# Score matmuls of paired heads: from 64 contraction rows to 128, over key tiles with zeros

## The chip, the cores and the metric

The kernel runs on the eight cores of one Trainium2 chip. Each core takes one of four sequences and one half of its positions; no core speaks to another. The metric is the time on the device, in microseconds (us), of the slowest core; lower is better. TensorE (PE in the profile, PEld its weight loads) multiplies matrices, VectorE is DVE, ScalarE is ACT, GpSimd is POOL, and SyncE (SP) issues the transfers.

## The reference

Two decoder layers over `x` (4 x 512 x 512), each with attention, cross attention or a scan over a context, and a feed-forward network. What matters here is the second layer's attention, with 16 heads, a part of 128 features and a rotary part of 64 features that all heads share on the key's side:

```python
cq = _ln(x @ Wq_down.T, q_ln_g, q_ln_b)
q = (cq @ Wq_up.T + bq_up).reshape(B, T, H, DN + DR).transpose(0, 2, 1, 3)
q_nope, q_rope = (q[..., :DN], q[..., DN:])
q_rope = _rope(q_rope, cos, sin)
kv = x @ Wkv_down.T
c_kv = _ln(kv[..., :KVL], kv_ln_g, kv_ln_b)
k_rope = _rope(kv[..., KVL:], cos, sin)
kvu = (c_kv @ Wkv_up.T + bkv_up).reshape(B, T, H, DN + DV).transpose(0, 2, 1, 3)
k_nope, v = (kvu[..., :DN], kvu[..., DN:])
...
scores = jnp.einsum('bhqd,bhkd->bhqk', q_full, k_full) / float(np.sqrt(DN + DR))
attn = jax.nn.softmax(scores, axis=-1)
out = jnp.einsum('bhqk,bhkd->bhqd', attn, v)
```

Here H = 16, DN = DV = 128, DR = 64, T = 512. `q_full` and `k_full` are the two parts joined; the key's rotary part `k_rope` is one tensor of 64 features for all heads.

## The kernel before

The stages run one after the other, each in a block of its own that all engines leave together: the context, the first layer's attention, its feed-forward network, then `stage_latent1` (line 1906) with `latent_down` and `latent_heads`, and `stage_last`. Products that need more accuracy than one pass gives are split: an operand is kept as a high part and a low part (what the high part leaves over, `lo_part`, line 112), and `mm3` (lines 106 to 108) adds three matmuls: high x high, high x low, low x high.

`latent_down` (from line 1172) projects the normalised `x` down to the latents `g.cq` and `g.ckv` and to the rotary key. The key is transposed so that its 64 features stand on partitions 0 to 63 and once more on 64 to 127. ScalarE copies the high part of both into `g.kr` (line 1266) and of the lower half into `g.kr_below` (line 1267). VectorE then overwrites the lower half of `g.kr` with the low part (in its list after `multiply(1)`, waiting on `kr_hi`). So `g.kr` holds the key's high part on partitions 0 to 63 and its low part below, and `g.kr_below` holds the high part on 64 to 127.

`latent_heads` (from line 1434) goes through 8 pairs of heads `r`, and in each pair through the heads `u` = 0, 1 and through four tiles `q` of 128 query positions. Every engine has one written list of instructions and works it off in order; semaphores hold the lists together. TensorE's list for one (r, u, q) is: four transposes of this head's probabilities (L1873), the scores of the NEXT head for the same q (`scores`), then for u = 0 the output projection of the pair before (`project`, three or six matmuls through `mm3`, tile `pair_o`), then a product that prepares the next pair (`fill`, tile `pair_g`: `qr`, `kn`, `qn` with 3 or 9 matmuls of 512 columns). After the four q come eight matmuls probabilities x v (L1896), and for u = 1 two v products (`behind`), each of six matmuls of 256 columns. A `fill` waits until its bank of PSUM has been read, by VectorE's low part (L1723) or by ScalarE.

One score is five matmuls of 512 columns into one bank `pair_s`: three of `mm3` over the 128 features (L106 to L108), one of 128 rows over `qr1` and `g.kr` (L1844: the query's rotary high part, held twice, times the key's high and low parts), and one over `qr2` (L1846). `qr2` holds the low parts of the rotary queries of both heads of the pair: head 0 on partitions 0 to 63, head 1 on 64 to 127. L1846 therefore contracts over 64 rows, `lanes`, with `g.kr` for head 0 and `g.kr_below` for head 1. It signals `s_ps`.

VectorE's list for one (r, u, q): the maximum over the next head's score (L1728, waits for `s_ps`), for u = 0 the addition of the projection into `X` (L1741), one step of a scan of 512 time steps (L1746; the scan of the next part of the layer is woven into this loop, 64 steps in all), the reciprocal of the softmax's sum (L1732) and for head 0 the scaling (L1735), then low parts (L1723). In u = 0 it also has the rotary work for the next pair (L1702, L1706, L1709). ScalarE has the exponentials (L1626), copies of the transposed probabilities (L1655), the scan's decays (L1622), high parts (L1611, L1616, L1614, L1424) and the output's bias (L1688). GpSimd has the scan's products (L1564, L1584, L1586) and low parts of weights.

Of the kernel before, what the change touches and what calls it, by code (L numbers as in the profile page):

```python
# [17 lines left out]
F32 = mybir.dt.float32  # L18
F32R = mybir.dt.float32r
# [6 lines left out]
P = 128  # L26
NB = 4
NT = 512
# [28 lines left out]
H1, DN, DR, DV, QL, KVL = 16, 128, 64, 128, 384, 128  # L57
# [1114 lines left out]
def latent_down(nc, g, s):  # L1172
    with ExitStack() as ctx:
# [7 lines left out]
        NCH = KQ + 1  # L1181
# [15 lines left out]
        up = [ps(f"down_t{k}", [P, NT]) for k in range(2)] + tp + cp[0:1]  # L1197
# [4 lines left out]
        cols = lambda t: slice(t * P, (t + 1) * P)  # L1202
# [8 lines left out]
        with nc.Block() as block:  # L1211
# [11 lines left out]
            @block.scalar  # L1223
            def _(act):
                def normalise(t):
                    act.activation(xn[:, t], g.X[:, t], ACT.Identity, bias=d.nmr[:, t:t + 1], scale=d.rstd[:, t:t + 1]).then_inc(s["norm"], 1)

                def x_hi(t):
                    act.wait_ge(s["xt"], t + 1)
                    act.copy(xt[:, 0, :, cols(t)], turned(t)).then_inc(s["hi"], 1)  # L1230

                normalise(0)
                normalise(1)
                act.wait_ge(d.s["w_load"], 16)
                for k in range(KD):
                    act.copy(wpart(0, k), wraw[:, k * QK:(k + 1) * QK]).then_inc(s["w_hi"], 1)
                    if k == 1:
                        x_hi(0)
                normalise(2)
                normalise(3)  # L1240
                for t in range(1, NP):
                    x_hi(t)

                act.wait_ge(g.s["c_load"], 48)
                act.activation(g.a_all[:], g.a_all[:], ACT.Exp).then_inc(g.s["a_exp"], 1)
                for t in range(NP):
                    act.wait_ge(s["d_ps"], t + 1)
                    act.copy(down[:, t, 0:QL], cp[t % 2][:, 0:QL])
                    act.copy(down[:, t, QL:], kp[t % 2][:, 0:QK - QL]).then_inc(s["d_in"], 1)
                    if t < KQ:  # L1250
                        pair_hi(act, g, "q", 0, t)
                    if t == KQ - 1:
                        pair_hi(act, g, "kv", 0, 0)
                        pair_hi(act, g, "o", 0, 0)

                def scale(c, half, out, done):
                    act.wait_ge(s["t_ps"], NCH * half + c + 1)
                    act.activation(out, turned_latent(c, half), ACT.Identity, bias=offset[c], scale=gain[c]).then_inc(done, 1)


                act.wait_ge(s["gb"], 1)
                for c in range(NCH):
                    scale(c, 0, scaled[:, 0, c], s["t_mul0"])
                    scale(c, 0, latent(c, 0, 0), s["t_hi0"])
                act.wait_ge(s["kr_ps"], 1)
                act.copy(g.kr[:], up[NCH][:]).then_inc(s["kr_hi"], 1)
                act.copy(g.kr_below[DR:], up[NCH][DR:]).then_inc(s["kr_hi"], 1)

                for c in range(KQ):
                    act.wait_ge(s["t_mul1"], c + 1)  # L1270
                    act.copy(latent(c, 0, 1), scaled[:, 1, c]).then_inc(s["t_hi1"], 1)
                    if c == 0:
                        scale(KQ, 1, scaled[:, 1, KQ], s["kv_mul1"])
                        scale(KQ, 1, latent(KQ, 0, 1), s["kv_hi1"])
# [17 lines left out]
            @block.vector  # L1292
            def _(dve):
                def x_lo(t):
                    dve.wait_ge(s["hi"], t + 1)
                    lo_part(dve, xt[:, 1, :, cols(t)], turned(t), xt[:, 0, :, cols(t)]).then_inc(s["lo"], 1)

                def key(t):

                    a, half = down[:, t, QL + KVL:], DR // 2  # L1300
                    dve.tensor_tensor(kr[:, t, 0], a, table[:, 0, t], ALU.mult).then_inc(s["kr"], 1)
                    dve.tensor_tensor(kr2[:, t, 0:half], a[:, half:], table[:, 1, t, 0:half], ALU.mult).then_inc(s["kr"], 1)
                    dve.tensor_tensor(kr2[:, t, half:], a[:, 0:half], table[:, 1, t, half:], ALU.mult).then_inc(s["kr"], 1)
                    dve.wait_ge(s["kr"], 5 * t + 3)
                    dve.tensor_tensor(kr[:, t, 0], kr[:, t, 0], kr2[:, t], ALU.add).then_inc(s["kr"], 1)
                    dve.wait_ge(s["kr"], 5 * t + 4)
                    dve.tensor_copy(kr[:, t, 1], kr[:, t, 0]).then_inc(s["kr"], 1)

                for k in range(KD // 2):
                    dve.wait_ge(s["w_hi"], k + 1)  # L1310
                    lo_part(dve, wpart(1, k), wraw[:, k * QK:(k + 1) * QK], wpart(0, k)).then_inc(s["w_lo_a"], 1)

                dve.wait_ge(s["load"], 32)
                dve.tensor_scalar(gb[:, 0:2 * KQ], gb[:, 0:2 * KQ], SCALE1, None, ALU.mult).then_inc(s["gb"], 1)
                for t in range(NP):
                    x_lo(t)
                dve.wait_ge(g.s["a_exp"], 1)
                dve.tensor_scalar(g.a_all[:], g.a_all[:], -1.0, None, ALU.mult).then_inc(g.s["consts"], 1)
                dve.tensor_scalar(g.bias[:, :, 0:3], g.bias[:, :, 0:3], SCALE1, None, ALU.mult).then_inc(g.s["consts"], 1)

                for t in range(NP):
                    dve.wait_ge(s["d_in"], t + 1)
                    parts = (down[:, t, 0:QL], down[:, t, QL:QL + KVL])
                    for n, part in enumerate(parts):
                        last = dve.bn_stats(stats[:, 2 * t + n, :], part)
                    last.then_inc(s["stats"], 1)
                    dve.wait_ge(s["stats"], t + 1)
                    for n in range(2):
                        last = dve.bn_aggr(mv[:, 2 * t + n, :], stats[:, 2 * t + n, :])
                    last.then_inc(s["var"], 1)  # L1330
                    key(t)
                    dve.wait_ge(s["rstd"], t + 1)
                    for n, part in enumerate(parts):
                        k = 2 * t + n
                        dve.tensor_scalar(part, part, mv[:, k, 0:1], rstd[:, k:k + 1], ALU.subtract, ALU.mult).then_inc(s["norm2"], 1)


                def multiply(c):
                    dve.wait_ge(s["t_ps"], NCH + c + 1)
                    dve.tensor_scalar(scaled[:, 1, c], turned_latent(c, 1), gain[c], offset[c], ALU.mult, ALU.add).then_inc(s["t_mul1"], 1)  # L1340

                def low(c):
                    if c < KQ:
                        dve.wait_ge(s["t_hi1"], c + 1)
                    else:
                        dve.wait_ge(s["kv_mul1"], 1)
                        dve.wait_ge(s["kv_hi1"], 1)
                    lo_part(dve, latent(c, 1, 1), scaled[:, 1, c], latent(c, 0, 1)).then_inc(s["t_lo"], 1)

                dve.wait_ge(s["gb"], 1)  # L1350
                multiply(0)
                multiply(1)

                dve.wait_ge(s["kr_hi"], 2)
                below = slice(DR, 2 * DR)
                lo_part(dve, g.kr[below], up[NCH][below], g.kr[below]).then_inc(s["kr_lo"], 1)
                low(0)
                for c in range(2, KQ):
                    multiply(c)
                    low(c - 1)  # L1360
                for c in range(KQ - 1, NCH):
                    low(c)
# [71 lines left out]
def latent_heads(nc, g, s):  # L1434
    with ExitStack() as ctx:
# [15 lines left out]
        qr2 = sb("pair_qr2", [P, 2, NT], F32R)  # L1451
# [10 lines left out]
        sc = [ps(f"pair_s{k}", [P, NT]) for k in range(2)]  # L1462
# [49 lines left out]
        with nc.Block() as block:  # L1512
# [292 lines left out]
            def _(pe):  # L1805
# [28 lines left out]
                def scores(r, u, q):  # L1834
# [5 lines left out]
                    if n >= 2:  # L1840
                        pe.wait_ge(s["exp"], n - 1)
                    cols = slice(q * P, (q + 1) * P)
                    mm3(pe, sc[q % 2][:], [qn[:, u, h, cols] for h in range(2)], [kn[:, u, h] for h in range(2)], True, False)
                    pe.matmul(sc[q % 2][:], qr1[:, r % 2, u, cols], g.kr[:], start=False, stop=False)  # L1844
                    lanes = slice(u * DR, (u + 1) * DR)
                    pe.matmul(sc[q % 2][:], qr2[lanes, r % 2, cols], (g.kr_below if u else g.kr)[lanes], start=False,  # L1846
                              stop=True).then_inc(s["s_ps"], 1)

                def project(r, tok, out, heads=range(U)):
                    if tok == 0:  # L1850
# [11 lines left out]
                for q in range(NP):  # L1862
                    scores(0, 0, q)
# [42 lines left out]
def stage_latent1(nc, g, down):  # L1906
    with ExitStack() as ctx:
        sb, ps, sems = tensors(nc, ctx)
# [8 lines left out]
        g.cq = sb("latent_cq", [P, 2, KQ, NT], F32R)  # L1917
        g.ckv = sb("latent_ckv", [P, 2, NT], F32R)

        g.kr, g.kr_below = sb("latent_kr", [P, NT], F32R), sb("latent_kr_below", [P, NT], F32R)  # L1920
        latent_down(nc, g, s1)
        down.close()
        latent_heads(nc, g, g.s)
# [397 lines left out]
```

## Time and profile before

| | |
|---|---|
| median of 3 runs | 786.49 us (782.34 to 801.95) |
| the profiled execution | 786.88 us |
| its span, slowest core (core 3) | 785.1 us |
| spans of the eight cores | 774.2 to 785.1 us |
| PE busy in the span | 631.7 us (80%) |
| DVE busy | 572.6 us (73%) |
| ACT busy | 409.9 us (52%) |
| POOL busy | 440.8 us (56%) |
| `latent_down`, `latent_heads` | about 358 to 392 us, 392 to 747 us |

A line of a timeline gives the start and the length in us, the engine, the line of the kernel, the operation, output and inputs with their sizes, and in brackets how long the engine had been idle and what ended that. Matmuls are pipelined: the next one starts before the modelled end of the one before, so the distance between starts is the real step. The granted clock is TensorE's, as a share of 2.4 GHz: 1.00 is 2.4, 0.50 is 1.2 GHz. Rows are of core 3 where no core is named.

### The profile page before, as it was taken

How to read it: one execution, taken by the hardware profiler on the slowest of the kernel's cores; microseconds unless marked ns; L12 is line 12 of the kernel's file. 1: busy time of each engine (PE TensorE's matmuls, PEld its weight loads, DVE VectorE, ACT ScalarE, POOL GpSimd, SP SyncE). 2: the span in 40 equal slices, each digit the busy share in tenths (PEclk: the TensorE clock that was granted, in tenths of full speed). 3: DMA queues.
4: the chain of work that ended last, by engine and by line, in shares of the span. 5: the costliest groups of instructions: out<-in, count | busy, mean ns of one | idle time of the engine just before them, and what ended most of it. 6: DMA issues, size and time to landing. Idle time of an engine off the chain costs nothing. (4 is left out here: it accounts for less than half of the span.)

```text
span 785.1 us, 8287 instructions; the slowest of 8 cores (774.2 to 785.1 us)
## 1 busy us (share of the span) xinstructions
PE 631.7 (80%) x2610; PEld 459.6 (59%) x2610; DVE 572.6 (73%) x849; ACT 409.9 (52%) x731; POOL 440.8 (56%) x382
## 2 busy tenths in 40 slices
PE   4357688557959999985669899999999998998545
PEld 3237577436748878865555565666666565765322
DVE  4993866523999898983834869687778778786666
ACT  4566655346535343415534756565665757575322
POOL 0330755312695474502513988887887978788610
PEclk9757999776867878877876999999999999999859
DMA  9303224245763535224054323233232330300050
GB/s 260 108 8 118 74 56 130 74 127 169 240 206 92 176 124 153 79 75 114 1 104 75 89 59 77 67 79 73 68 78 73 73 78 21 86 27 17 0 221 27
DMA packets 33738, 74.15 MB, mean 94 GB/s; under 512 B 5744, under 2 KB 10992, under 8 KB 33184
## 3 DMA queue, kind: packets, MB, share of 16 engines
q1 hardware_dynamic: 33696, 73.63, 33.7%
q8 instruction: 21, 0.34, 0.2%
q14 instruction: 21, 0.17, 0.1%
HBM read 62.41 MB, written 4.92 MB: 86 GB/s over the span
## 5 line engine op out<-in xcount | busy, mean ns | idle before, releaser
L1746 DVE TENSOR_TENSOR_SCAN scan_state<-scan_da,scan_state 128x512 f32<-128x512 f32 x64 | 104.6, 1635 | 18.9 <-POOL scan_state L1564 12.3
L1564 POOL TENSOR_TENSOR scan_state<-scan_u,scan_rows_b 128x512 f32<-128x512 f32 x64 | 91.4, 1429 | 0.0
L1584 POOL TENSOR_TENSOR scan_state<-scan_state,scan_rows_c 128x256 f32<-128x256 f32 x64 | 54.5, 852 | 61.2 <-DVE scan_state L1746 61.2
L1586 POOL TENSOR_TENSOR scan_y<-scan_y,scan_state 128x256 f32<-128x256 f32 x64 | 69.1, 1080 | 5.0
L112 POOL TENSOR_TENSOR ffn_wgu<-down_raw,ffn_wgu 128x1024 fp32r<-128x1024 f32 x14 | 38.3, 2736 | 56.3 <-ACT ffn_wgu L960 56.3
L1728 DVE TENSOR_REDUCE pair_nmax<-pair_s 128x1 f32<-128x512 f32 x64 | 43.6, 681 | 35.0 <-PE pair_s L1846 35.0
L1896 PE MATMUL pair_o<-pair_pt,pair_v 128*128 128x512 f32 x128 | 57.7, 594 | 0.1
L1626 ACT ACTIVATE pair_probs<-pair_s,pair_nmax 128x512 f32<-128x512 f32 x64 | 44.0, 688 | 15.2 <-DVE pair_nmax L1728 15.2
L1622 ACT ACTIVATE scan_da<-scan_dt,scan_a_all 128x512 f32<-128x512 f32 x64 | 46.6, 730 | 1.1 <-DVE scan_state L1746 1.1
L1655 ACT COPY pair_pt<-pair_t 128x512 f32<-128x512 f32 x64 | 37.7, 588 | 12.0 <-PE pair_t L1873 12.0
L106 PE MATMUL pair_s<-pair_kn,pair_qn 128*128 128x512 f32 x64 | 32.7, 511 | 11.3 <-DVE pair_qn L1723 9.7
L1873 PE MATMUL pair_t<-ident,pair_probs 128*128 128x128 f32 x256 | 40.9, 284 | 0.0
L106 PE MATMUL ffn_g<-ffn_xt,ffn_wgu 128*128 128x512 f32 x64 | 30.1, 470 | 13.5 <-DVE ffn_h L1110 12.0
L112 POOL TENSOR_TENSOR pair_w<-pair_raw_q,pair_w 128x384 fp32r<-128x384 f32 x24 | 28.9, 1207 | 18.8 <-ACT pair_w L1424 18.8
L1873 PEld LDWEIGHTS pair_t<-ident,pair_probs 128*128 128x128 f32 x256 | 31.7, 145 | 13.3 <-issue 8.9
L1896 PEld LDWEIGHTS pair_o<-pair_pt,pair_v 128*128 128x128 f32 x128 | 24.1, 189 | 25.2 <-issue 23.0
L1631 ACT ACTIVATE pair_probs<-pair_probs,pair_prec 128x512 f32<-128x512 f32 x32 | 23.0, 723 | 28.7 <-DVE pair_prec L1732 28.7
L610 POOL TENSOR_TENSOR att_prod<-att_q,att_kv 128x512 f32<-128x512 f32 x16 | 20.3, 1289 | 25.1 <-ACT att_kv L536 18.3
L106 PE MATMUL pair_g<-latent_cq,pair_w 128*128 128x512 f32 x72 | 30.5, 423 | 4.4 <-PEq L81 3.6
L112 POOL TENSOR_TENSOR ffn_wd<-ffn_draw,ffn_wd 128x512 fp32r<-128x512 f32 x16 | 26.2, 1636 | 10.8 <-ACT ffn_wd L967 10.8
L106 PE MATMUL ffn_o<-ffn_wd,ffn_hh 128*128 128x512 f32 x64 | 28.1, 439 | 3.0 <-DVE ffn_hh L112 3.0
L1093 DVE TENSOR_SCALAR ternary_quant<-ternary_raw 128x704 bf16<-128x704 f32 x24 | 29.4, 1227 | 0.8
(364 smaller groups left out, 2037.3 us busy)
## 6 DMA issues: line engine op xcount, KB each, us to landing
down_raw<-in_ffn_w SPq DMA_DIRECT2D x24, 352.0 KB, 3.2
ternary_raw<-in_ffn_w SPq DMA_DIRECT2D x24, 352.0 KB, 4.4
down_raw<-in_ffn_w SPq DMA_DIRECT2D x16, 512.0 KB, 5.0
pair_raw_q<-in_pair_w SPq DMA_DIRECT2D x8, 576.0 KB, 3.8
wq_dram<-ternary_quant SPq DMA_DIRECT2D x24, 176.0 KB, 2.2
wq<-wq_dram SPq DMA_DIRECT2D x3, 1408.0 KB, 9.9
ffn_draw<-in_ffn_w SPq DMA_DIRECT2D x16, 256.0 KB, 4.2
pair_raw_o<-in_pair_w SPq DMA_DIRECT2D x8, 512.0 KB, 4.7
```

Source lines behind the costliest of these rows:

```text
L106: pe.matmul(out, a[0], b[0], start=start, stop=False)
L112: return engine.tensor_tensor(out, full, hi.bitcast(F32), ALU.subtract)
L1564: pool.tensor_tensor(st[:, m % 3], g.u[:, ct], rows_b[:, n % NROW], ALU.mult).then_inc(s["dbu"], 1)
L1584: pool.tensor_tensor(own, own, rows_c[:, n % NROW], ALU.mult).then_inc(s["z"], 1)
L1586: pool.tensor_tensor(g.y[:, ct], g.y[:, ct], own, ALU.add).then_inc(s["y"], 1)
L1622: act.activation(da[:, n % 2], g.dt[:, n % CT], ACT.Exp, scale=a_all[:, n % CT, n // CT:n // CT + 1]).then_inc(s["da"], 1)
L1626: act.activation(pr_[:, q], sc[q % 2][:], ACT.Exp, bias=nmax[:, q:q + 1], accum_out=psum_[:, q:q + 1]).then_inc(s["exp"], 1)
L1655: act.copy(pt[:, :, q * P:(q + 1) * P], tb[q % 2][:].rearrange("p (k q) -> p k q", k=NP)).then_inc(s["pt_in"], 1)
L1728: dve.tensor_reduce(nmax[:, q:q + 1], sc[q % 2][:], AX_X, ALU.max, negate=True).then_inc(s["nmax"], 1)
L1746: dve.tensor_tensor_scan(st[:, n % 3], da[:, n % 2], st[:, n % 3], 0.0, ALU.mult, ALU.add).then_inc(s["scan"], 1)
L1873: turned = pe.transpose(tb[q % 2][:, k * P:(k + 1) * P], pr_[:, q, k * P:(k + 1) * P], g.ident[:])
L1896: done = pe.matmul(ob[0][:], v[:, k, u * DV:(u + 1) * DV], pt[:, k], start=k == 0, stop=k == NP - 1)
```

## The change

The last matmul of every score contracts over all 128 rows. Its stationary operand becomes the whole `qr2` tile, with both heads' low parts, and its moving operand one of two new tiles, `g.kr_of[u]`: the key's high part on the 64 partitions of head u, zeros on the other 64. `g.kr_below` goes. ScalarE makes one more copy of 64 rows, VectorE fills two halves with zeros at the head of its list in `latent_down`, and its later wait is for three copies instead of two.

```diff
@@ latent_down, ScalarE
                 act.copy(g.kr[:], up[NCH][:]).then_inc(s["kr_hi"], 1)
-                act.copy(g.kr_below[DR:], up[NCH][DR:]).then_inc(s["kr_hi"], 1)
+                act.copy(g.kr_of[0][0:DR], up[NCH][0:DR]).then_inc(s["kr_hi"], 1)
+                act.copy(g.kr_of[1][DR:], up[NCH][DR:]).then_inc(s["kr_hi"], 1)
@@ latent_down, VectorE
+                dve.memset(g.kr_of[0][DR:].bitcast(F32), 0.0)
+                dve.memset(g.kr_of[1][0:DR].bitcast(F32), 0.0)
                 for k in range(KD // 2):
                     dve.wait_ge(s["w_hi"], k + 1)
...
-                dve.wait_ge(s["kr_hi"], 2)
+                dve.wait_ge(s["kr_hi"], 3)
                 below = slice(DR, 2 * DR)
                 lo_part(dve, g.kr[below], up[NCH][below], g.kr[below]).then_inc(s["kr_lo"], 1)
@@ latent_heads, TensorE, scores
                     pe.matmul(sc[q % 2][:], qr1[:, r % 2, u, cols], g.kr[:], start=False, stop=False)
-                    lanes = slice(u * DR, (u + 1) * DR)
-                    pe.matmul(sc[q % 2][:], qr2[lanes, r % 2, cols], (g.kr_below if u else g.kr)[lanes], start=False,
-                              stop=True).then_inc(s["s_ps"], 1)
+                    pe.matmul(sc[q % 2][:], qr2[:, r % 2, cols], g.kr_of[u][:], start=False, stop=True).then_inc(s["s_ps"], 1)
@@ stage_latent1
-        g.kr, g.kr_below = sb("latent_kr", [P, NT], F32R), sb("latent_kr_below", [P, NT], F32R)
+        g.kr = sb("latent_kr", [P, NT], F32R)
+
+        g.kr_of = [sb(f"latent_kr_of{u}", [P, NT], F32R) for u in range(2)]
```

## Rows read from the trace of the kernel before

**Rows 1.** One stretch: its us; PE, PEld, DVE, ACT, POOL busy; granted clock; DMA.

```profile
593.00:630.00 37.00, 34.10 (x141) 22.53 (x140) 30.57 (x41) 23.89 (x48) 31.19 (x28) 1.00 0.34 78
```

**Rows 2.** Who TensorE waited for, 445 to 720 us (total us, times, longest).

```profile
PE pair_g L106 <- DVE pair_qn L1723: 8.0, 6, 1.4
PE pair_s L106 <- DVE pair_qn L1723: 7.6, 5, 1.5
```

**Rows 3.** Instructions on the score tile by form (ns min/median/max).

```profile
L1844 PE MATMUL pair_s<-latent_kr,pair_qr x64: 387/397/628, 413.5 to 716.3; 128*128 128x512 f32 x64
...
L1846 PE MATMUL pair_s<-latent_kr,pair_qr x32: 492/493/792, 414.0 to 696.7; 64*128 64x512 f32 x32
```

**Rows 4.** TensorE's timeline across one score, 570.5 to 571.9 us (start, length).

```profile
570.53 0.40 PE L108 MATMUL pair_s<-pair_kn,pair_qn 128*128 128x512 f32 x1
570.76 0.40 PE L1844 MATMUL pair_s<-latent_kr,pair_qr 128*128 128x512 f32 x1
571.09 0.49 PE L1846 MATMUL pair_s<-latent_kr,pair_qr 64*128 64x512 f32 x1
571.51 0.50 PE L106 MATMUL pair_g<-latent_ckv,pair_w 128*128 128x512 f32 x1
571.85 0.40 PE L107 MATMUL pair_g<-latent_ckv,pair_w 128*128 128x512 f32 x1
```

**Rows 5.** TensorE's timeline, the stalls and two 64-row matmuls between, 568 to 625 us.

```profile
568.02 0.50 PE L106 MATMUL pair_s<-pair_kn,pair_qn 128*128 128x512 f32 x1 [1.53 <-DVE pair_qn L1723]
...
584.00 0.38 PE L106 MATMUL pair_g<-pair_w,latent_ckv 128*128 128x256 f32 x1 [1.36 <-DVE pair_qn L1723]
...
586.28 0.50 PE L1846 MATMUL pair_s<-latent_kr_below,pair_qr 64*128 64x512 f32 x1
...
591.76 0.49 PE L1846 MATMUL pair_s<-latent_kr_below,pair_qr 64*128 64x512 f32 x1
...
624.88 0.39 PE L106 MATMUL pair_g<-pair_w,latent_ckv 128*128 128x256 f32 x1 [1.36 <-DVE pair_qn L1723]
```

**Rows 6.** VectorE's timeline, 589 to 618 us.

```profile
589.01 1.22 DVE L1746 TENSOR_TENSOR_SCAN scan_state<-scan_da,scan_state 128x512 f32<-128x512 f32 x1
592.29 0.69 DVE L1728 TENSOR_REDUCE pair_nmax<-pair_s 128x1 f32<-128x512 f32 x1 [2.07 <-PE pair_s L1846]
593.88 0.69 DVE L1741 TENSOR_TENSOR X<-X,pair_o 128x512 f32<-128x512 f32 x1 [0.89 <-PE pair_o L108]
594.48 2.18 DVE L1746 TENSOR_TENSOR_SCAN scan_state<-scan_da,scan_state 128x512 f32<-128x512 f32 x1
...
608.12 0.73 DVE L1723 SCALAR_TENSOR_TENSOR pair_qn<-pair_g,pair_bias,pair_qn 128x512 fp32r<-128x512 f32 x1
...
617.99 1.68 DVE L1746 TENSOR_TENSOR_SCAN scan_state<-scan_da,scan_state 128x512 f32<-128x512 f32 x1 [0.97 <-POOL scan_state L1564]
```

**Rows 7.** VectorE's timeline, at the start of the head loop.

```profile
429.73 0.69 DVE L1728 TENSOR_REDUCE pair_nmax<-pair_s 128x1 f32<-128x512 f32 x1 [2.26 <-PE pair_s L1846]
```

**Rows 8.** VectorE's timeline, in the last pair.

```profile
719.90 1.67 DVE L1746 TENSOR_TENSOR_SCAN scan_state<-scan_da,scan_state 128x512 f32<-128x512 f32 x1 [0.51 <-POOL scan_state L1564]
```

**Rows 9.** Where the added copy and the added fills of zeros go, 360 to 389 us.

```profile
360.92 1.43 DVE L112 TENSOR_TENSOR down_w<-down_raw,down_w 128x576 fp32r<-128x576 f32 x2 [3.48 <-ACT down_w L1236]
...
386.90 0.58 ACT L1267 CAST latent_kr_below<-down_c 64x512 fp32r<-64x512 f32 x1
388.43 0.41 ACT L1271 CAST latent_cq<-down_scaled 128x256 fp32r<-128x256 f32 x1 [0.95 <-DVE down_scaled L1340]
```

**Rows 10.** Core 7, TensorE's timeline around a fall of the clock.

```profile
481.60 0.50 PE L106 MATMUL pair_s<-pair_kn,pair_qn 128*128 128x512 f32 x1 [1.53 <-DVE pair_qn L1723]
...
485.91 0.77 PE L1846 MATMUL pair_s<-latent_kr,pair_qr 64*128 64x512 f32 x1
486.61 0.50 PE L106 MATMUL pair_g<-latent_ckv,pair_w 128*128 128x512 f32 x1
...
522.68 0.50 PE L106 MATMUL pair_s<-pair_kn,pair_qn 128*128 128x512 f32 x1 [1.55 <-DVE pair_qn L1723]
```

## The prediction

> **What bounds the kernel now.** Read first the stretches by stage, then who waited for whom, then the timelines of TensorE and VectorE over one pair of heads. The change touches `latent_down` (358 to 392 us) for three small instructions and `latent_heads` (from 392 to 747 us) for 64 matmuls, all of them between 414 and 717 us, so the head loop decides. In a stretch of it TensorE looks full: 34.1 of 37 us, at the full granted clock, beside VectorE 30.6 and GpSimd 31.2 [rows 1]. That invites "TensorE is the bound". The waits say otherwise: TensorE stands still twice in a pair, each time until VectorE has written a low part of `pair_qn` [rows 2]. An engine that waits for another at two places of every turn is not the bound at those places; what it saves just before them only makes the wait longer.
>
> So I follow one turn, which takes 624.88 - 584.00 = 40.9 us [rows 5]. Stall A ends at 584.00, before the second v product. From there TensorE has no wait, and VectorE waits for it: 2.07 us for the second score's last matmul, then 0.89 us for the project behind it, at 593.88 [rows 6]. From 594.48 VectorE runs without an idle place through scans, rotary work, maxima and additions up to the low part that starts at 608.12 and ends at 608.85 [rows 6]; one turn behind 568.02, TensorE's stall B ends there [rows 5]. After B the chain is VectorE and GpSimd: the scan at 617.99 waited 0.97 us for GpSimd [rows 6], and the next stall A ends at 624.88 behind VectorE again. Of 40.9 us only the stretch from 584.0 to 593.9, about 10 us, is TensorE's. It holds two of the turn's eight scores, whose 64-row matmuls are at 586.28 and 591.76 [rows 5].
>
> **What one 64-row matmul costs.** The median of the 64-row matmul L1846 is 493 ns against 397 ns for the 128-row L1844 with the same 512 columns [rows 3]. Starts say more than lengths, since matmuls overlap. From L108 to L1844 is 0.23 us, the ordinary step. From L1844 to L1846 0.33, from L1846 to the next product 0.42, and from that to its second matmul 0.34: 571.85 - 570.76 = 1.09 us for three steps that elsewhere take 0.70 [rows 4]. So going to 64 rows and back costs 0.39 us, about 0.2 of it before the score is signalled (571.58, where a 128-row one would start at 570.99 and end at 571.39) and the rest behind it.
>
> The rows show 0.39 us round each narrow matmul and none round wide ones. The Trainium skill, "TensorEngine Tiling (Array Packing)", Key Properties, says that changing the tiling mode drains TensorE; by that the whole 0.39 goes, and the trace agrees. But "TensorE: Matmul & The Clock Gate", Why this matters for your kernels, says of small contractions that a single 32-row matmul takes the time of a 128-row one; by that alone the edit gives nothing on TensorE and the time stays, a rival below. The 493 against 397 ns speak for the first.
>
> **The change, part by part.**
> - The 64 matmuls: all have 128 rows afterwards, the same column count, the same accumulation. No operand comes from a new producer within the loop, and no wait is added there. I take the 0.39 us as gone in all of them, 25 us of TensorE time. Bounds of one: 0 (the price is not the width's) and 0.39.
> - On the path, in six turns whose stall A is followed by such a stretch: two scores, 2 x 0.39 = 0.78 us each, 4.7 us. Bounds: 0, and 8 x 0.39 = 3.1 us a turn were all of them on the path. I take 0.78, from the row nearest to the question, VectorE's two waits for TensorE [rows 6].
> - At the start of the loop TensorE leads until the maximum at 429.73, which waited 2.26 us for a score [rows 7]. Before it lie the first four scores and the first two of the next head: five whole ones and the 0.2 of the sixth, 2.1 us. The first of them run at the lower clock (L1846's longest, 792 ns [rows 3]), where being ahead means doing more of the later work slowly, so I take 1.8; bounds 0.6 and 2.1.
> - In the last pair the scan at 719.90 waits for GpSimd [rows 8], whose chain starts from the first addition of that pair. Only the first score counts: 0.4 us.
> - The added copy on ScalarE: the 64-row one there is takes 0.58 us, and the next instruction stood idle 0.95 us for VectorE [rows 9]. The copy fits into that. VectorE's `latent_kr` low part now waits for three copies, not two; behind it on VectorE are the latents' low parts and then the end of the stage. The third would end at 386.90 + 2 x 0.58 = 388.06, ahead of 388.43, by when only the first of the two scalings was there that VectorE does before this low part [rows 9]. I cost it at 0; uncovered it is 0.6.
> - The two fills with zeros on VectorE stand ahead of its first low part of the weights, before which it sat idle 3.48 us until ScalarE [rows 9]. At most 0.7 us each, the length of its other 128x512 operations [rows 6]; they go into that idle time. 0; uncovered 1.4.
>
> Sum: 4.7 + 1.8 + 0.4 = 6.9 us off.
>
> **What it gives back: the clock.** TensorE's idle places grow. Ahead of stall B it saves four scores (1.6 us) and the chain only 0.78, so 1.53 us becomes up to 2.3; ahead of A the chain gains nothing and TensorE four scores, so 1.36 becomes up to 2.9, less what waits for ScalarE take up between. The stalls are already borderline. On core 7 the same 1.53 us of idle time as elsewhere was followed by a fall from the 2.4 to the 1.2 GHz level: L1846 takes 0.77 us there instead of 0.49, and 481.60 to 486.61 took 5.0 us [rows 10] where the same instructions on the slowest core took 571.51 - 568.02 = 3.5 [rows 4, 5]. Yet this turn took 522.68 - 481.60 = 41.1 us [rows 10] against 40.9: behind stall B the loss of 1.5 us is eaten by stall A, and 0.2 remains. Behind stall A it would fall into the stretch that TensorE leads, at up to the whole 1.5. In the stretch of rows 1 the slowest core had no fall. With longer idle places I expect them: five of 0.2 behind B and one of 1.5 behind A, 2.5 us. That is a guess within bounds of 0 and 7 x (0.2 + 1.5) = 12 us.
>
> Sum of the forecast: -6.9 + 2.5 = -4.4. The profiled execution took 786.9 us (a span of 785.1 and 1.8 around it), 0.4 above the median of the runs shown, 786.5. So 782.1.
>
> **Rivals.**
> - TensorE is the bound after all: the chains of VectorE bend with it and all 64 x 0.39 = 25 us come off, 762. For it: 34.1 of 37 us. Against it: two stalls in each turn, and VectorE without a gap for 14 us. 8 in 100.
> - The price is not the width's, or the zeros cost as much: nothing changes, 786.5. For it only the rule on single small matmuls; against it rows 3 and 4. 8 in 100.
> - Slower, by the clock: with up to 2.9 us idle at A, the clock falls behind A in each of seven turns, 1.5 each, and behind B too, 0.2: 12 us against the 6.9, 791.6. It decides from about four falls behind A. For it: core 7 fell after 1.53. Against it: a fall behind B delays TensorE so that A shrinks, so both rarely come in one turn. 11 in 100.
> - VectorE's work is shifted against GpSimd's. A scan takes 1.22 us at 589.01 and 2.18 at 594.48 [rows 6], in the same kind of operation, depending on what GpSimd runs beside it. One such a turn is 7 us either way: 775 or 789. 11 in 100, half to each side.
> - The forecast, 782, has 62 in 100, its own range 777 to 787 (no fall at all: 779.6; the start giving its 0.6, two falls more behind A: 786).
>
> Outside 773 to 790 lie the first rival and most of the third, some 17 in 100, so that is the range. The measurement of this kernel tells about 2% (16 us) from no change. Faster by more: the first rival and a little of the fourth, 0.09. Slower by more than 2% needs every fall and every shift: 0.02. Within: 0.89.
>
> **What would show it.** Right: L1846 at about 395 ns; L1844 to the product's second matmul in 0.70 us; TensorE's stalls of 1.4 and 1.5 us still there and longer; VectorE's waits of 2.07 and 0.89 us shorter by some 0.4 to 0.8 together; a turn of 40.1 us where no clock falls; stretches with a granted clock under 1.00 in the loop. TensorE's busy time falls by far more than the span. Wrong: stalls of TensorE gone and a turn near 38 us (first rival), L1846 still at 493 ns (second), a turn above 40.9 us with half-clock stretches behind the v products (third), VectorE's unbroken run from the second addition to stall B another length than 14.4 us (fourth).

## The result, and the profile after

After the change the kernel takes 779.5 us (median of 20 runs, 777.2 to 787.2). The kernel before, run beside it in 20 runs, has a median of 782.3 us; the three runs shown ahead of the prediction lie above that. The ratio is 0.9967, with an interval of 0.9952 to 0.9981: 2.6 us faster, or 0.33%. Forecast was 4.4 us, or 0.56%, and 782.1 us, within a range of 773 to 790. The gain is real by its interval and well within the 2%.

The profiled execution has a span of 777.0 us (before 785.1), again with core 3 ending last, and TensorE is busy 596.7 us (before 631.7). Of the 35 us between them 20 lie in the head loop (288.6 us of busy time from the first score to the last addition of `pair_o`, then 268.2); the other 15 lie ahead of it, where TensorE's instructions are the same before and after. So some 20 us of TensorE's work went and 2.6 us of time came off.

First the instructions on the score tile by form, for the kernel after (ns, min/median/max), against [rows 3]:

```profile
L1847 PE MATMUL pair_s<-latent_kr,pair_qr x64: 389/397/632, 409.7 to 708.1; 128*128 128x512 f32 x64
...
L1848 PE MATMUL pair_s<-latent_kr_of,pair_qr x64: 387/393/632, 410.1 to 708.3; 128*128 128x512 f32 x64
```

The matmul that was 493 ns is 393 ns, as any other of 512 columns. Next, whom TensorE waited for on core 3 from 445 to 720 us, against [rows 2]:

```profile
PE pair_s L106 <- DVE pair_qn L1726: 13.7, 6, 2.5
PE pair_g L106 <- DVE pair_qn L1726: 12.9, 7, 2.5
```

The same two stalls, at the same instructions and behind the same writer, as 7.6 and 8.0 us in total before. The 11 us that they grew by are about half of what TensorE saved. TensorE's timeline on core 3 over two turns and one score, against [rows 4] and [rows 5]:

```profile
519.69 0.50 PE L106 MATMUL pair_s<-pair_kn,pair_qn 128*128 128x512 f32 x1 [2.53 <-DVE pair_qn L1726]
...
535.70 0.44 PE L106 MATMUL pair_g<-pair_w,latent_ckv 128*128 128x256 f32 x1 [1.94 <-DVE pair_qn L1726]
...
536.15 0.42 PE L108 MATMUL pair_g<-pair_w,latent_ckv 128*128 128x256 f32 x1
...
537.72 0.78 PE L106 MATMUL pair_s<-pair_kn,pair_qn 128*128 128x512 f32 x1
...
561.51 0.50 PE L106 MATMUL pair_s<-pair_kn,pair_qn 128*128 128x512 f32 x1 [2.52 <-DVE pair_qn L1726]
...
563.93 0.39 PE L1847 MATMUL pair_s<-latent_kr,pair_qr 128*128 128x512 f32 x1
564.15 0.40 PE L1848 MATMUL pair_s<-latent_kr_of,pair_qr 128*128 128x512 f32 x1
564.39 0.40 PE L106 MATMUL pair_g<-latent_ckv,pair_w 128*128 128x512 f32 x1
564.62 0.40 PE L107 MATMUL pair_g<-latent_ckv,pair_w 128*128 128x512 f32 x1
...
577.51 0.39 PE L106 MATMUL pair_g<-pair_w,latent_ckv 128*128 128x256 f32 x1 [1.92 <-DVE pair_qn L1726]
...
601.78 0.50 PE L106 MATMUL pair_s<-pair_kn,pair_qn 128*128 128x512 f32 x1 [2.54 <-DVE pair_qn L1726]
```

Three readings. From L1847 to the product's second matmul are 564.62 - 563.93 = 0.69 us where they were 1.09 [rows 4]. From one stall B to the next are 601.78 - 561.51 = 40.27 us, where a turn took 40.9. But the turn ahead of it took 561.51 - 519.69 = 41.82: after its stall A of 1.94 us the v product's matmuls take 0.42 us where they have 0.28 at the full clock, and the first matmul of the next score 0.78 instead of 0.48. The clock has gone from its 2.4 to its 1.2 GHz level, and the turn loses 1.55 us. The stretches of core 3 show the same (us; PE, PEld, DVE, ACT, POOL busy; granted clock; DMA):

```profile
535.70:541.70 6.00, 6.00 (x24) 5.26 (x25) 2.43 (x5) 1.80 (x3) 3.25 (x4) 0.72 0.26 66
556.00:596.00 40.00, 35.07 (x157) 25.80 (x157) 32.23 (x43) 26.13 (x53) 34.50 (x31) 1.00 0.27 73
```

Every core has one or two such turns of 41.8 or 41.9 us, besides a first turn (from the second pair's first score to the third's) of 42.9 to 43.2 on six cores, where it is 41.6 on the two without a fall behind A. The turn of the last pair but one takes 38.4 us without a fall, and 40.0 or 40.1 on three cores with one behind A. In the kernel before no turn behind the first was above 41.1 us, and the first took 42.2 or 42.3; no clock fell behind a stall A there. VectorE's timeline, on core 3, against [rows 6]:

```profile
585.21 0.69 DVE L1731 TENSOR_REDUCE pair_nmax<-pair_s 128x1 f32<-128x512 f32 x1 [1.87 <-PE pair_s L1848]
586.62 0.69 DVE L1744 TENSOR_TENSOR X<-X,pair_o 128x512 f32<-128x512 f32 x1 [0.71 <-PE pair_o L108]
587.22 1.32 DVE L1749 TENSOR_TENSOR_SCAN scan_state<-scan_da,scan_state 128x512 f32<-128x512 f32 x1
...
588.52 1.67 DVE L1705 TENSOR_TENSOR pair_rot<-pair_qr,pair_rope 128x512 f32<-128x512 f32 x1
...
601.00 0.73 DVE L1726 SCALAR_TENSOR_TENSOR pair_qn<-pair_g,pair_bias,pair_qn 128x512 fp32r<-128x512 f32 x1
```

From the end of stall A to the second addition are 586.62 - 577.51 = 9.11 us, before 593.88 - 584.00 = 9.88 [rows 5, 6]: 0.77 less. From that addition to the end of stall B are 601.78 - 586.62 = 15.16, before 608.89 - 593.88 = 15.01 (608.89 is the start of the matmul that ends stall B there): 0.15 is given back there, where the scan is shorter (1.32 against 2.18 us) and the first rotary operation longer (1.67 us; it was 0.67 in this place before).

### The profile page after: what moved, and what is told of

Its sections match the earlier page's. It is cut to its first block and busy times, and to the rows that moved or that the text cites. A ratio compares the mean times of both kernels' runs of the same rounds, so it can differ in the third digit from the quotient of the medians.

```text
span 777.0 us, 8290 instructions; the slowest of 8 cores (767.5 to 777.0 us)
## 1 busy us (share of the span) xinstructions
PE 596.7 (77%) x2610; PEld 453.4 (58%) x2610; DVE 573.0 (74%) x851; ACT 410.7 (53%) x732; POOL 444.7 (57%) x382
## 5 line engine op out<-in xcount | busy, mean ns | idle before, releaser
L1749 DVE TENSOR_TENSOR_SCAN scan_state<-scan_da,scan_state 128x512 f32<-128x512 f32 x64 | 100.2, 1567 | 19.8 <-POOL scan_state L1567 13.1
L1567 POOL TENSOR_TENSOR scan_state<-scan_u,scan_rows_b 128x512 f32<-128x512 f32 x64 | 96.6, 1509 | 0.0
L1874 PEld LDWEIGHTS pair_t<-ident,pair_probs 128*128 128x128 f32 x256 | 33.8, 148 | 11.5 <-issue 5.0
L106 PE MATMUL ffn_o<-ffn_wd,ffn_hh 128*128 128x512 f32 x64 | 25.9, 405 | 5.6 <-DVE ffn_hh L112 5.5
L112 POOL TENSOR_TENSOR att_w<-ctx_raw,att_w 128x1024 fp32r<-128x1024 f32 x5 | 12.6, 2546 | 29.8 <-ACT att_w L252 29.8
```

The costliest lines, as they stand in the source:

```text
L106: pe.matmul(out, a[0], b[0], start=start, stop=False)
L112: return engine.tensor_tensor(out, full, hi.bitcast(F32), ALU.subtract)
L1567: pool.tensor_tensor(st[:, m % 3], g.u[:, ct], rows_b[:, n % NROW], ALU.mult).then_inc(s["dbu"], 1)
L1749: dve.tensor_tensor_scan(st[:, n % 3], da[:, n % 2], st[:, n % 3], 0.0, ALU.mult, ALU.add).then_inc(s["scan"], 1)
L1874: turned = pe.transpose(tb[q % 2][:, k * P:(k + 1) * P], pr_[:, q, k * P:(k + 1) * P], g.ident[:])
```

## The experiments

Diffs are to the changed kernel, but for one. Where a ratio is given, it is against the kernel before, timed beside it. A and B are the two stalls as in the prediction.

**1 and 2. The edit in two pieces.** The first makes only the two scores behind stall A 128 rows wide, a quarter of all; the second only the others.

```diff
+ lanes = slice(None) if (u == 1 and q < 2) else slice(u * DR, (u + 1) * DR)
- pe.matmul(sc[q % 2][:], qr2[:, r % 2, cols], g.kr_of[u][:], start=False, stop=True).then_inc(s["s_ps"], 1)
+ pe.matmul(sc[q % 2][:], qr2[lanes, r % 2, cols], g.kr_of[u][lanes], start=False, stop=True).then_inc(s["s_ps"], 1)
```

(The second has `not` before the condition's parenthesis.)

> 128 rows only in the 16 scores that lie in the stretch TensorE leads (head 1, q 0 and 1, issued in the first half of a turn); the other 48 stay at 64 rows, read from the new tiles. Theory (only that stretch is on the path, and longer idle places bring falls of the clock that give most of it back): a turn of 40.2 to 40.3 us as in the changed kernel, stall B (ahead of the pair's first score) up to 2.1 us, stall A 1.4 as before the change, so hardly a fall behind A in the loop; ratio to the kernel before 0.993 to 0.996, no slower than the full change though only a quarter of it is made. Rival (TensorE's time counts everywhere, and the gain came in proportion to the matmuls): a quarter of the gain, a turn of 40.7 us, ratio 0.999.

> The other 48 scores at 128 rows, those 16 at 64. Theory: the turn without a fall stays at 40.9 us, stalls A and B grow (A to 1.9, B to 2.0 or more), the clock falls behind A in some turns at 1.6 us each; ratio to the kernel before 1.001 to 1.006, slower although TensorE has about 18 us less to do. Rival (in proportion): three quarters of the gain, ratio 0.9975.

Measured: 0.9953 (0.9934 to 0.9971) for the quarter, 1.0017 (0.9994 to 1.0041) for the other three. The stalls of TensorE's timeline on the slowest core, first of the quarter alone:

```profile
564.83 0.50 PE L106 MATMUL pair_s<-pair_kn,pair_qn 128*128 128x512 f32 x1 [1.78 <-DVE pair_qn L1726]
...
580.81 0.38 PE L106 MATMUL pair_g<-pair_w,latent_ckv 128*128 128x256 f32 x1 [1.36 <-DVE pair_qn L1726]
...
605.09 0.50 PE L106 MATMUL pair_s<-pair_kn,pair_qn 128*128 128x512 f32 x1 [1.77 <-DVE pair_qn L1726]
```

and of the other three quarters:

```profile
563.95 0.50 PE L106 MATMUL pair_s<-pair_kn,pair_qn 128*128 128x512 f32 x1 [1.92 <-DVE pair_qn L1726]
...
604.84 0.50 PE L106 MATMUL pair_s<-pair_kn,pair_qn 128*128 128x512 f32 x1 [1.91 <-DVE pair_qn L1726]
620.84 0.56 PE L106 MATMUL pair_g<-pair_w,latent_ckv 128*128 128x256 f32 x1 [1.92 <-DVE pair_qn L1726]
...
647.32 0.50 PE L106 MATMUL pair_s<-pair_kn,pair_qn 128*128 128x512 f32 x1 [1.92 <-DVE pair_qn L1726]
```

The quarter gives the whole shorter turn, 605.09 - 564.83 = 40.26 us, and its stall A stays at the 1.36 us it had. The rest gives no shorter turn (604.84 - 563.95 = 40.89), makes both stalls 1.9 us long, and has a turn with a fall behind A: 647.32 - 604.84 = 42.48. That turn is a rare one, though: of the 40 turns behind the first, on all eight cores, it alone has a fall behind A. On six cores the clock falls behind B in every turn instead, and they take 41.0 to 41.1 us up to the last pair but one. The price of the other six scores lies in the first turn, 43.6 to 43.8 us on all eight cores against 42.2 before. So two of the eight scores of a turn carry the gain inside the loop. That the other six make the kernel slower is not shown: 1.0017 lies within what was expected, but its interval reaches below 1.

**3. The tiles, the copy and the zeros alone.** All last matmuls have 64 rows as before, and read the new tiles.

```diff
+ lanes = slice(None) if False else slice(u * DR, (u + 1) * DR)
+ pe.matmul(sc[q % 2][:], qr2[lanes, r % 2, cols], g.kr_of[u][lanes], start=False, stop=True).then_inc(s["s_ps"], 1)
```

> The added copy, the two fills with zeros, the wait for three copies and the new tiles, but all 64 matmuls still over 64 rows. Both theories: hidden, ratio to the kernel before 0.999 to 1.001. If the copy and the fills lay on the path, up to 2.0 us more, 1.0025.

Measured: 1.0000 (0.9981 to 1.0018). Its stalls on the slowest core are those of [rows 5]:

```profile
566.48 0.50 PE L106 MATMUL pair_s<-pair_kn,pair_qn 128*128 128x512 f32 x1 [1.53 <-DVE pair_qn L1726]
...
607.39 0.50 PE L106 MATMUL pair_s<-pair_kn,pair_qn 128*128 128x512 f32 x1 [1.53 <-DVE pair_qn L1726]
```

The copy and the fills cost nothing that can be measured. The interval still leaves room for 1.4 us either way.

**4. What a 64-row matmul's price hangs on.** All last matmuls have 64 rows, and each is issued twice; the product of the low part is added twice.

```diff
+ lanes = slice(None) if False else slice(u * DR, (u + 1) * DR)
+ pe.matmul(sc[q % 2][:], qr2[lanes, r % 2, cols], g.kr_of[u][lanes], start=False, stop=False)
+ pe.matmul(sc[q % 2][:], qr2[lanes, r % 2, cols], g.kr_of[u][lanes], start=False, stop=True).then_inc(s["s_ps"], 1)
```

> All 64-row matmuls narrow as before the change, and each issued twice in a row with the same operands, so the query's low part times the key's high part is added twice. The price of 0.39 us around a narrow matmul is either paid for the change of row count (two changes a score, however many narrow matmuls stand between them) or for every narrow matmul. Changes: from L1847's start to the second matmul of the product behind it 1.09 + 0.23 = 1.32 us, the second narrow one 0.23 us behind the first. Every narrow one: 1.09 + 0.39 + 0.23 = 1.5 to 1.7 us.

Measured, in a single execution: 792.5 us; the median of the kernel before, beside it, is 783.4. TensorE's timeline on the slowest core across one score, to be read beside [rows 4]:

```profile
575.11 0.40 PE L1847 MATMUL pair_s<-latent_kr,pair_qr 128*128 128x512 f32 x1
575.43 0.50 PE L1849 MATMUL pair_s<-latent_kr_of,pair_qr 64*128 64x512 f32 x1
575.78 0.39 PE L1850 MATMUL pair_s<-latent_kr_of,pair_qr 64*128 64x512 f32 x1
576.09 0.50 PE L106 MATMUL pair_g<-latent_ckv,pair_w 128*128 128x512 f32 x1
576.43 0.40 PE L107 MATMUL pair_g<-latent_ckv,pair_w 128*128 128x512 f32 x1
```

The second matmul of 64 rows takes 0.39 us, not 0.50, and the four steps take 576.43 - 575.11 = 1.32 us: the 1.09 of before and 0.23 more, which is what an ordinary step takes. The rival had expected 1.5 to 1.7. So the 0.39 us is paid for going from 128 rows to 64 and back, and a second narrow matmul adds nothing to it. How it spreads over the steps was expected otherwise: the second narrow matmul starts 575.78 - 575.43 = 0.35 us behind the first, not 0.23, and the two steps behind it are 0.31 and 0.34 where a single narrow one has 0.42 and 0.34 [rows 4].

**5. Stalls A and B filled.** TensorE gets matmuls whose result nobody reads: six ahead of stall B, five ahead of stall A, into the tiles of the transposes, at points where these are free. All last matmuls are 128 rows wide.

```diff
+ def keep_busy(out, n):
+     for _ in range(n):
+         pe.matmul(out[:], g.kr[:, 0:P], g.kr[:], start=True, stop=True)
...
  turned.then_inc(s["t_ps2"], 1)
+ if u == 1 and q == 0:
+     keep_busy(tb[1], 6)
...
  for f in behind(u):
+     if f == 6:
+         keep_busy(tb[0], 5)
      fill(r + 1, f)
```

> The full change, and matmuls whose result nobody reads put into the two idle places: six of 512 columns ahead of stall B and five ahead of the second v product (stall A), 1.4 and 1.2 us at the full clock, less than the 2.5 and 1.9 us of the stalls. Theory (the clock gives back): no fall in the loop, every turn 40.2 to 40.3 us, the last pair 1.5 us shorter too; ratio to the kernel before 0.988 to 0.992. Rival (the return comes from VectorE's and GpSimd's order, not from the clock): ratio 0.997 as without them, or above it by the added matmuls.

**6. The same in the kernel before.** The same lines, in the kernel before the change.

> The kernel before with the same added matmuls. Its stalls (1.4 and 1.5 us) are nearly filled by them, its clock fell in the loop only behind B, at 0.2 us, once at the loop's start and in the last pair. Theory: turns of 40.9 to 41.0 us, the last pair up to 1.5 us shorter; ratio 0.997 to 1.001. If the clock gave as much back before the change as after it, the ratio would be as far below 1 as that of the full change with and without the added matmuls, 0.992 to 0.994.

Measured: 0.9911 (0.9884 to 0.9938) with the change, 1.0013 (0.9990 to 1.0036) without it. The stalls of the former on the slowest core:

```profile
563.87 0.50 PE L106 MATMUL pair_s<-pair_kn,pair_qn 128*128 128x512 f32 x1 [1.16 <-DVE pair_qn L1726]
...
579.87 0.39 PE L106 MATMUL pair_g<-pair_w,latent_ckv 128*128 128x256 f32 x1 [0.78 <-DVE pair_qn L1726]
...
604.14 0.50 PE L106 MATMUL pair_s<-pair_kn,pair_qn 128*128 128x512 f32 x1 [1.14 <-DVE pair_qn L1726]
```

The idle places are 1.2 and 0.8 us, the turn is 604.14 - 563.87 = 40.27, and every turn between the first pair and the last but one is 40.2 or 40.3 on every core. More work on TensorE makes the kernel faster here, and what it changes is the idle places in front of the falls. In the kernel before the same work gains nothing: there was no fall behind A to be prevented, and in the turn from the last pair but one, where TensorE has little idle time, it costs (40.5 us against 39.2), and from the last pair's first score to the last addition of `pair_o` it costs 0.7 more (31.1 against 30.4).

**7 and 8. One stall filled at a time.** Only the five matmuls ahead of A, or only the six ahead of B.

> The full change with only the five added matmuls ahead of the second v product. Theory (a fall behind A costs 1.6 us, one behind B 0.1 to 0.2, since A then eats the loss): no fall behind A from the second pair on, falls behind B in most turns, turns of 40.3 to 40.5 us; ratio 0.991 to 0.994. Rival (a fall costs the same wherever it comes): no better than the full change with stall A unfilled, 0.996.

> The full change with only the six added matmuls ahead of stall B. Theory: no fall behind B any more, so nothing shortens A, and the clock falls behind A in more turns than in the full change, 41.8 us each: ratio 0.995 to 1.000, no better than the full change's 0.9967, though the last pair's fall goes (1.5 us). Rival (same cost everywhere): 0.994.

Measured: 0.9944 (0.9923 to 0.9965) with A filled, 0.9982 (0.9962 to 1.0001) with B filled. Stalls of the slowest core, with A filled:

```profile
564.87 0.50 PE L106 MATMUL pair_s<-pair_kn,pair_qn 128*128 128x512 f32 x1 [2.52 <-DVE pair_qn L1726]
605.22 0.50 PE L106 MATMUL pair_s<-pair_kn,pair_qn 128*128 128x512 f32 x1 [2.52 <-DVE pair_qn L1726]
```

and with B filled:

```profile
562.56 0.50 PE L106 MATMUL pair_s<-pair_kn,pair_qn 128*128 128x512 f32 x1 [1.13 <-DVE pair_qn L1726]
578.56 0.39 PE L106 MATMUL pair_g<-pair_w,latent_ckv 128*128 128x256 f32 x1 [1.92 <-DVE pair_qn L1726]
604.42 0.50 PE L106 MATMUL pair_s<-pair_kn,pair_qn 128*128 128x512 f32 x1 [1.14 <-DVE pair_qn L1726]
```

With A filled, stalls of 2.5 us at B stay and are often followed by a fall, but the turns are 40.2 to 40.6 us (here 605.22 - 564.87 = 40.35): the stall A of such a turn is gone from the rows above, since it has taken up the loss. With B filled, the stall of 1.92 us at A stays, and the turn is 604.42 - 562.56 = 41.86. So a fall behind B costs 0.1 to 0.4 us and one behind A 1.6. In the turn of the last pair but one a fall at B can cost more: 38.7 to 39.2 us against 38.4 on three cores of the changed kernel. With B filled the clock falls behind A 24 times in the loop, all cores taken together, where the changed kernel has 18; that there would be more was expected. With A filled it does so once. The ratio with A filled was expected between 0.991 and 0.994 and came out just above. The ratios alone do not separate either from the changed kernel's 0.9967 (0.9952 to 0.9981); the turns do.

**9. The first stall A too.** In experiment 5 the turn of the first pair still took 43.2 us with a fall behind its stall A of 2.15 us on seven cores. Ten matmuls stand there instead of five.

```diff
+     if f == 6:
+         keep_busy(tb[0], 5 if r else 10)
```

> As the full change kept busy, with ten instead of five added matmuls at the first pair's stall A, which is longer than the others (3.3 us) and behind which the clock still fell on seven cores. Theory: the turn from the second pair's first score to the third's goes from 43.2 to 41.7 us on those cores, ratio 0.987 to 0.991, 0.002 under the run with five; the fastest version so far.

Measured: 0.9916 (0.9898 to 0.9933), the stalls of the first turn on the slowest core being

```profile
440.98 0.50 PE L106 MATMUL pair_s<-pair_kn,pair_qn 128*128 128x512 f32 x1 [0.66 <-DVE pair_qn L1726]
458.38 0.39 PE L106 MATMUL pair_g<-pair_w,latent_ckv 128*128 128x256 f32 x1 [1.01 <-DVE pair_qn L1726]
482.64 0.50 PE L106 MATMUL pair_s<-pair_kn,pair_qn 128*128 128x512 f32 x1 [1.15 <-DVE pair_qn L1726]
```

The turn came down to 482.64 - 440.98 = 41.66 us on all cores, as expected; the ratio did not follow. It stands beside other executions of the kernel before than experiment 5 does, and the two intervals are wider than the 0.002 in question. The traces settle it for the loop: from the first score to the end of the last addition of `pair_o` the median core takes 298.8 us, in experiment 5 300.3. So 1.5 us reached the loop's end; whether they reached the kernel's is open.

**10. Filled only where TensorE is idle.** As experiment 9, without the six matmuls in the last pair but one.

```diff
+ if u == 1 and q == 0 and r != PAIRS - 2:
+     keep_busy(tb[1], 6)
```

> As the run with ten added matmuls in the first pair, but none ahead of stall B before the last pair's scores: GpSimd has less work there, stall B is 0.7 us only, and the six added matmuls had made that turn 39.0 instead of 38.4 us. Theory: 38.4 to 38.5 us again, the other turns unchanged; ratio 0.001 under the run with them, 0.990 to 0.991. If the added matmuls are not what lengthens that turn, 39.0 us and no difference.

Measured: 0.9889 (0.9872 to 0.9906), 774.3 us: faster than both kernels, and a little below the 0.990 to 0.991 expected. The turn in question takes 38.4 us again on all cores, as expected, but nothing came of it: from the last pair's first score to the last addition of `pair_o` the cores now take 29.6 us where they took 29.1 in experiment 9. The six matmuls had only moved that first score, and the whole loop takes 298.8 us on the median core in both. So far as the loop shows, the lower ratio is not this edit's doing. The stretch from 450 to 700 us on its core 3 (columns as above), and then the stalls of the slowest core:

```profile
450.00:700.00 250.00, 236.07 (x1058) 174.22 (x1057) 201.15 (x266) 162.08 (x319) 212.46 (x185) 1.00 0.29 66
```

```profile
560.71 0.50 PE L106 MATMUL pair_s<-pair_kn,pair_qn 128*128 128x512 f32 x1 [1.16 <-DVE pair_qn L1726]
...
601.04 0.50 PE L106 MATMUL pair_s<-pair_kn,pair_qn 128*128 128x512 f32 x1 [1.17 <-DVE pair_qn L1726]
```

The granted clock of this stretch is 1.00 on all eight cores, where it is 0.97 to 0.99 in the changed kernel. From the first instruction on the score tile to the end of the last addition of `pair_o` to X, the cores take 298.1 to 299.0 us; in the changed kernel 300.5 to 304.9, in the kernel before 303.4 to 307.4. Of the 8.7 us that the ratio says (1.11% of 783.4), some 5.7 (medians 304.5 and 298.8) lie in this loop. The rest lies ahead of the loop and behind it, where the cores' times vary by several us from one execution to the next, and the part of it that the added matmuls cause stays open.

## Why the prediction was right, and which terms missed

- **The bound.** Right. TensorE had 92% busy time and was not the bound; both stalls stayed and grew. The rival that all 25 us come off is out, by the turn of 40.27 us and by experiment 2, which takes off three quarters of that work for nothing.
- **The price of a narrow matmul.** Right in size, 0.39 us: 1.09 became 0.69. The second rival, that nothing changes, is out. Experiment 4 adds what the trace of before could not show, that it is the change of rows that is paid. "TensorEngine Tiling (Array Packing)", Key Properties, in the Trainium skill says that a changed tiling mode drains TensorE, and the trace agrees that the change is what is paid, with 0.39 us for the way there and back.
- **Two scores of a turn on the path.** Right: 0.77 us where 0.78 was worked out, and experiment 1 shows that these two alone carry it. The turn gained only 0.65 (40.9 to 40.25), because 0.15 is lost again behind the second addition, between VectorE and GpSimd. That is the fourth rival in small; it was seen, not tried. Over six turns without a fall that is 4.0 us (0.6, four times 0.65, 0.8) against 4.7.
- **The start of the loop.** On the five cores whose start ran alike in the profile before, 0.8 us where 1.8 was taken. Here is VectorE's timeline on core 5, one of them, from the first maximum to the one ahead of the rotary work, before

```profile
412.00 0.69 DVE L1728 TENSOR_REDUCE pair_nmax<-pair_s 128x1 f32<-128x512 f32 x1 [4.04 <-PE pair_s L1846]
...
419.38 0.68 DVE L1728 TENSOR_REDUCE pair_nmax<-pair_s 128x1 f32<-128x512 f32 x1
...
423.27 0.69 DVE L1728 TENSOR_REDUCE pair_nmax<-pair_s 128x1 f32<-128x512 f32 x1 [2.08 <-PE pair_s L1846]
```

and after

```profile
409.64 0.69 DVE L1731 TENSOR_REDUCE pair_nmax<-pair_s 128x1 f32<-128x512 f32 x1 [3.75 <-PE pair_s L1848]
...
416.93 0.69 DVE L1731 TENSOR_REDUCE pair_nmax<-pair_s 128x1 f32<-128x512 f32 x1
...
420.12 0.69 DVE L1731 TENSOR_REDUCE pair_nmax<-pair_s 128x1 f32<-128x512 f32 x1 [1.37 <-PE pair_s L1848]
```

The step I had taken for granted was that TensorE leads for five scores. The fifth maximum waits for no TensorE, before or after, and up to it the stretch takes 7.38 us before and 7.29 after: four savings give 0.1. Only the last step shrank, from 3.89 to 3.19. Behind it TensorE waits 1.02 us for ScalarE's exponentials where it waited 0.67 before, and 0.23 and 1.08 us more for ScalarE at two places where it had not waited, and from the first score of this pair to that of the next only 0.4 us is left (28.4 to 28.0). On the other three cores the low clock lasted longer (6.4 to 12.4 us of the first pair, on these five 3.4 to 4.1). These are the first pairs of core 3, first score to first score, before and after:

```profile
412.05:443.98 31.93, 29.08 (x90) 17.22 (x90) 19.85 (x30) 16.24 (x35) 19.82 (x16) 0.81 0.42 80
408.27:436.28 28.01, 23.29 (x90) 16.41 (x90) 20.50 (x30) 16.25 (x35) 19.83 (x16) 0.92 0.50 92
```

From 414 to 430 us TensorE was busy without a gap before, and its granted clock was 0.68 all the same. On the mean of the eight cores the stretch to the sixth maximum went from 12.3 to 10.5 us, the 1.8 forecast, and the first pair from 29.2 to 27.9. So 1.3 us were left at its end where the cores that ran alike kept 0.4; the rest went with the longer time at the low clock. It is not the chance of one trace. In experiments 1, 3 and 6 and in the kernel before, where the loop's first four scores have a 64-row matmul, the first pair takes 28.1 to 33.1 us; in all the others but experiment 4, where these four are wide, 26.0 to 28.1. With two narrow matmuls in each, in experiment 4, it takes 34.3 to 36.8. Why the clock rises later behind narrow matmuls is not shown.
- **The last pair.** 0.8 us for 0.4: from its first score to the last addition of `pair_o` the cores take 30.4 us before and 29.6 after, and 30.0 in experiments 1 and 2 alike, so both halves of the edit count there. The added copy and fills: 0, right (experiment 3).
- **The clock.** The mechanism was right, its size too small, and its make-up another. Taken were five falls behind B of 0.2 and one behind A of 1.5, 2.5 us. The cores of the changed kernel had one to four falls behind A in the loop, 18 in all, and 13 behind B. At 1.6 us for each of the former they make 3.6 us a core, and the turns say the same: against the turns without a fall (41.6, four times 40.25, 38.4) the mean core loses 1.1, 1.9 and 0.8, 3.9 us. The stalls became 2.5 us at B, above the 2.3 that I gave as the most, and 1.9 at A. The third rival had the right price and too high a count. That the clock takes the gain is shown by experiments 5, 7, 8 and 10.
- **The sum.** In the loop, on the mean core of one execution each, the start gave 1.29 us, the turns 4.29 (with what falls behind B had cost before the change), the last pair 0.76, and the clock took 3.90: 2.44 us off, where -6.9 and +2.5 was forecast. The timed medians say 2.7. So the clock was the term that missed most. The absolute forecast of 782.1 is 2.6 us above the measured time, and that close by luck: it stands on 786.5, the median of three runs, 4.2 us above the 782.3 of twenty, and takes off 1.7 us too much, and the two errors partly cancel. Of the 8.1 us between the profiled spans 3.8 lie ahead of the loop (412.05 against 408.27), which the changed matmuls don't reach, and 4.8 in it.

## What to carry to other kernels

When a matmul gets cheaper on an engine that waits elsewhere, count which of its instances stand between the end of a stall and the next engine's work: here two of eight in a turn; the other six only lengthened the stalls there. Ask then what the longer idle places do to TensorE's clock, and where the fall would land; ahead of a long wait it costs little (0.1 to 0.4 us in most turns), at the head of the stretch that TensorE leads it costs all (1.6 us). Where TensorE has time to spare, some matmuls nobody reads, put just ahead of the stall and short enough to end within it, can be worth more than the saving was: on the median core the loop went from 304.5 to 302.4 us by the change, and to 298.8 with them.

## What the runs showed of the hardware that I had not expected

- A second 64-row matmul behind the first adds 0.23 us to the whole, as much as an ordinary one of 128 rows (1.32 us against 1.09); the extra 0.39 us is paid once for the way to 64 rows and back, at the full clock.
- With 64-row matmuls in the loop's first four scores the clock stayed at its 1.2 GHz level for up to 12.4 us of the first pair before and up to 15.0 in experiment 3; with wide ones in their place, in the changed kernel, for 3.3 to 6.1.
- The clock fell behind idle places of 1.9 us at A in some turns and not in others of the same core (535.70 and 577.51 above, both 1.9 us), so the idle place in front of it does not by itself tell which turn will fall.
- Eleven more matmuls in a turn took 0.6% off the time of the changed kernel (0.9911 against 0.9967), and nothing off the kernel before (1.0013, 0.9990 to 1.0036).
